# Output projection moved behind the scores in TensorE's list of an attention pipeline

### Which function is being tuned?

```python
for L in (0, 1):                                   # x: 32 x 128 x 128, ctx: 32 x 120 x 128
    xn = layernorm(x)
    q, k, v = heads(xn @ wq.T), heads(ctx @ wk.T), heads(ctx @ wv.T)
    scores = einsum('bhqd,bhkd->bhqk', q, k) / sqrt(8) + bias     # L0: a mask, L1: 32 x 128 x 120
    out = einsum('bhqk,bhkd->bhqd', softmax(scores), v)           # L1: out * head_scales
    x = x + tanh(g_xattn[L]) * (out @ wo.T)        # the output projection
    x = x + tanh(g_ffn[L]) * experts(layernorm(x)) # its router is worked out in the same loop
```

### Which lines change?

In `step` of PE's list, in both layers, the output projection of the batch before changes places with the bias of the fourth group and the scores of the next batch. It then stands last in the step, and the next thing on PE is the turning of the fourth group at the head of the next step.

```diff
                 if after is not None:
                     biases(after, w, 2)
-                if before is not None:
-                    project_out(before, w)
                 if after is not None:
                     biases(after, w, 3)
                     scores(after, w)
+                if before is not None:
+                    project_out(before, w)
```

### What did one profiled run look like?

How to read it: one execution, slowest core, us unless ns; L and a number is a source line. 1 busy time by engine, 2 the same in 40 slices (tenths; PEclk the granted TensorE clock), 3 DMA queues, 4 the chain that set the end, 5 groups by cost and what they waited for, 6 DMA issues and landing times. The chain is left out here.

```text
span 1087.0 us, 30598 instructions
## 1 busy us (share of the span) xinstructions
PE 802.0 (74%) x9969; PEld 595.8 (55%) x9969; DVE 704.8 (65%) x2228; ACT 496.6 (46%) x1719; POOL 573.7 (53%) x958
## 2 busy tenths in 40 slices
PE   0899999999944887289898898899811297666670
PEld 0677777777722666166666666666611166554560
DVE  2589999999967333168888888888768744331110
ACT  0677777777710211066666666666600042222220
POOL 4334443434214574576676676676100367777776
PEclk9999999999965999599999999999955599888885
DMA  4112211121130341221221221221000223333333
GB/s 130 59 58 73 84 65 65 69 81 66 65 100 8 102 123 46 72 74 34 66 75 54 67 72 53 67 72 40 17 21 0 62 66 62 61 61 65 62 30 28
DMA packets 64374, 67.27 MB, mean 62 GB/s; under 512 B 23934, under 2 KB 50924, under 8 KB 64290
## 3 DMA queue, kind: packets, MB, share of 16 engines
q1 hardware_dynamic: 50466, 56.53, 16.9%
q0 software_dynamic: 13824, 9.66, 6.5%
HBM read 44.06 MB, written 27.39 MB: 66 GB/s over the span
## 5 line engine op out<-in xcount | busy, mean ns | idle before, releaser
L534 ACT ACTIVATE P<-bank,mx 128x120 f32<-128x120 f32 x1024 | 275.1, 417 | 24.3 <-DVE mx L701 24.3
L439 PE MATMUL bank<-ident,P 128*120 128x128 f32 x1024 | 165.3, 284 | 19.9 <-ACT P L534 18.3
L701 DVE TENSOR_REDUCE mx<-bank 128x4 f32<-128x480 f32 x256 | 149.8, 648 | 7.2 <-PE bank L426 4.6
L439 PEld LDWEIGHTS bank<-ident,P 128*120 128x120 f32 x1024 | 107.3, 137 | 62.4 <-issue 31.1
L598 POOL TENSOR_SCALAR rs<-mv 128x1 f32<-128x1 f32 x128 | 28.4, 222 | 184.1 <-DVE mv L683 184.1
L1502 POOL DMA_INDIRECT out<-y,add_token x64 | 102.5, 1602 | 23.4 <-issue 21.9
L625 POOL TENSOR_TENSOR Qm<-qf,qmask 128x512 f32<-128x512 f32 x64 | 66.6, 1041 | 87.1 <-ACT qf L518 87.1
L455 PE MATMUL bank<-PT,Vb 120*32 120x128 f32 x2048 | 105.9, 279 | 0.0
L455 PE MATMUL bank<-PT,headcols 120*32 120x128 f32 x2048 | 102.8, 273 | 0.0
L416 PE MATMUL bank<-bp,identb 128*128 128x480 bf16 x384 | 99.8, 371 | 1.2 <-POOL bp L617 1.2
L546 ACT ACTIVATE PT<-bank,kept 120x512 f32<-120x512 f32 x64 | 44.2, 690 | 105.1 <-issue 85.8
(11 more groups left out here) (237 smaller groups left out, 1790.5 us busy)
## 6 DMA issues: line engine op xcount, KB each, us to landing
choice_rows<-zeros SPq DMA_DIRECT2D x32, 384.0 KB, 2.4
yrows<-choice_rows SPq DMA_DIRECT2D x32, 384.0 KB, 3.1
w<-in_w13T SPq DMA_DIRECT2D x8, 704.0 KB, 4.1
token_rows<-payload SPq DMA_DIRECT2D x32, 128.0 KB, 1.7
ctx<-in_ctxT SPq DMA_DIRECT2D x64, 60.0 KB, 1.9
w<-in_w2T SPq DMA_DIRECT2D x8, 352.0 KB
token_rows<-payload SPq DMA_DIRECT2D x32, 68.0 KB, 1.6
X<-in_x SPq DMA_DIRECT2D x8, 256.0 KB
```

The lines of the kernel that those rows point to most:

```text
L439: mm = nc.tensor.transpose(TB[r % 2][0:KV, S * j:S * j + S], t.P[:, r, j, :], t.ident[:])
L534: e = nc.scalar.activation(t.P[:, r, j, :], heads(SC[r])[:, j, :], ACT.Exp, bias=t.mx[:, G * r + j:G * r + j + 1], scale=-1.0)
L701: ve.tensor_reduce(t.mx[:, G * r:G * r + G], heads(SC[r]), AX.X, ALU.min).then_inc(ev.mins, 1)
```

### What were the times without the change?

| | before |
|---|---|
| median of 3 runs | 1090.11 us (1090.04 to 1091.79) |
| profiled execution: its own time, its span | 1088.71 us, 1087.0 us |
| mean granted TensorE clock | 0.891 |
| PE busy over the span | 802.0 us (74%) |
| DVE busy | 704.8 us (65%) |
| ACT busy | 496.6 us (46%) |
| POOL busy | 573.7 us (53%) |
| from 60 to 300 us (attention of layer 0): PE, DVE, ACT, POOL | 222.0, 225.2, 182.4, 94.9 of 240 us; clock 1.00 |
| from 500 to 810 us (attention of layer 1): PE, DVE, ACT, POOL | 263.7, 256.6, 189.2, 177.7 of 310 us; clock 0.97 |

### What happened to the run time?

The kernel now needs 4.2% more time.

| | before | after |
|---|---|---|
| median | 1090.07 us (1087.46 to 1091.79, 8 runs) | 1135.43 us (1134.45 to 1138.24, 8 runs) |
| ratio, 95% interval | | 1.0422, 1.0408 to 1.0435 |
| profiled execution: its own time, its span | 1088.71 us, 1087.0 us | 1133.39 us, 1131.7 us |
| mean granted TensorE clock | 0.891 | 0.893 |
| first to last residual, layer 0 (31 steps) | 251.8 us | 293.6 us |

What follows compares the result with a forecast made beforehand. The prediction took DVE's in-order list, busy 94% of layer 0's stretch, to set the step. About 41 us in layer 0 and 11 us in layer 1 made about 52 us slower, 1141 us, range 1118 to 1157 us.

Steps and rivals of the forecast that it cites:

- PE gains nothing in layer 0: Layer 0, PE: the fourth bias needs the last exponentials, so the scores at 104.12 us already start as early as they can.
- the residual starts 1.3 us later in layer 0, and the delay reaches the exponentials, 41 us: Layer 0, DVE: residual at about 105.7 instead of 104.41 us, following DVE work unchanged, about 41 us over 32 steps.
- layer 1's term: Layer 1, DVE: residual 0.65 us later, half estimated to come back, leaving 0.35 us a step, 11 us over 32 steps.
- The way to a gain that the prediction named: Layer 1: late residual absorbed in DVE's gaps, PE's removed 1.08 us wait kept, 35 us, 1055 us; faster given 0.05.

### Why was the prediction right in its sum and wrong in one term?

The prediction said 1141 us, within 1118 to 1157; 1135.4 us was measured. The main cause of the slowdown is that in layer 0 the output projection stands behind the scores in PE's in-order list. DVE's in-order list stands still at the residual until the projection is done, and behind the residual lie the extrema that start the next step's exponentials. Layer 0's attention grew by 41.8 us, of 44.7 us in the span. With the projection in front of the scores, but behind the fourth bias, it grew by only 5.7 us. (A small slip: 41 and 11 us on the median of 1090 us are 1142 us; 1141 is the sum on the profiled execution's 1088.7.)

- The step "PE gains nothing in layer 0" was right. The fourth bias waits for the last exponentials in either order; the scores start 0.36 us after these end, before and after.
- The step "the residual starts 1.3 us later in layer 0, and the delay reaches the exponentials, 41 us" was right in mechanism and size. It waits 1.4 us a step (40.4 us in 28 waits), and the layer grew by 1.35 us a step. With the residual put at the end of DVE's list in layer 0, behind work that does not need it, the kernel took 1110.4 us and 28 of 43 us in layer 0 came back in spite of the late projection. So it is DVE's order that turns the larger part of the delay into lost time; the other 15 us were not traced to a cause by a run.
- The step that failed is layer 1's term: "the residual comes 0.65 us later, half of which comes back because PE is ahead and the first turning no longer waits, 11 us". In the real kernel the move in layer 1 alone cost 2.2 us (1093.15 against 1091.0 us). The two sizes that the step names were only somewhat small: the residual waited 0.95 us a step, and a little under half of that, 0.4, came back at the turnings, which alone would have made the term larger than 11 us. What failed it is that the step counted every other operation of DVE as unchanged, and one was not: the addition of the experts' rows (the output of the first layer's experts, added to x) became 0.6 us shorter. With GpSimd's making of the masked queries cut to a quarter in layer 1, so that this addition was short in the old order too, the same move cost 20.8 us (1092.26 against 1071.43), more than the forecast.
- So what the prediction lacked is the thing that hid the cost. Before, DVE's addition of the experts' rows started 0.1 to 0.2 us behind GpSimd's operation on the queries and took 1017 ns; with the late residual it starts ahead of that operation in most steps and takes 439 ns. Cutting GpSimd's operation from 1040 to 399 ns without moving anything brought the addition to 377 ns and the kernel from 1091.3 to 1071.4 us, so the slow addition is caused by GpSimd's operation and was on the path. That kernel writes one of four masked copies and so computes another attention in layer 1. The Trainium skill, SBUF — State Buffer, section "Who interferes with whom", says that a DVE instruction with two SBUF inputs contends with a GpSimd instruction that reads SBUF, and that issue order decides who blocks. The trace agrees: the addition reads ysum and X from SBUF, and it is 1.08 us long when it starts 0.11 us behind the making of the queries. It is 0.51 us when it starts 0.32 us ahead of it, and even there it starts 0.05 us behind a GpSimd operation of 0.41 us and ends 0.15 us behind that one.
- The way to a gain that the prediction named, that PE's removed wait of 1.08 us for oT (the normalised output) is kept and gives 1055 us, did not come about with the scores in front of the projection: in layer 1 PE's waits for oT, 19.2 us in 200 us, gave place to 21.8 us of waits for exponentials. With only the fourth bias in front of the projection, in both layers, the wait is filled, the residual is not held up, and layer 1 fell by 28.9 us, the kernel to 1068.4 us. The change thus went one operation too far: half of the move gains 22.6 us (1091.0 to 1068.4), the whole loses 45. Since layer 0 lost 5.7 us by it, the half move in layer 1 alone should be better still; no run shows that.

That the sum came out so near is partly luck: layer 1's 11 us were too many by 9, which a range of 39 us covers, and the cost was that small only because a contention that the prediction did not know of gave back nearly as much as the late residual took.

### What carries over to other kernels?

- When an operation is moved back in an in-order queue to fill a wait, count what now stands between its input and its consumer, and look at what stands behind the consumer in its own queue. Here 0.4 to 0.5 us of projection behind 1.17 us of scores held up DVE's whole list, while the same move past one bias alone gained 2.1%.
- A null in a stage can be two effects that cancel. Before calling a stage indifferent, compare the mean duration of every group, also those that the change does not touch: a DVE operation at 1017 ns against 439 ns was the sign here.
- Where DVE adds two SBUF tensors beside a GpSimd operation, their phase is part of the schedule: with the GpSimd operation cut from 1040 to 399 ns, and nothing moved, the kernel was 19.9 us shorter.

### What did the runs show of the hardware that was not expected?

The size of it was not expected, and neither was its regularity. DVE's addition of 128x128 f32 with both tensors in SBUF took 250 ns at its shortest. Where an operation of GpSimd had started 0.06 to 0.22 us ahead of it, the addition ended about 0.15 us behind the end of that operation. That made it 970 to 1100 ns long behind a GpSimd product of 1.04 us, 400 to 510 ns behind one of 0.41 us, and 330 to 470 ns behind the product cut to 0.40 us. The lost time lies in the duration of the addition's row and shows in no wait.

The loss is not symmetric. GpSimd's product took 1.04 us when it was first, 1.09 us in the step shown above, in which 0.19 us of the two overlapped, and at most 1.19 us, 0.15 us more than alone; the addition lost up to 0.85 us. Which of the two goes first can't be read from rows that start within 0.05 us of one another: after the change the addition started 0.03 to 0.04 us behind the recorded start of the product in four steps and took 250 ns in three of them (the product 1.19 us) and 1.14 us in the fourth (the product 1.04 us).
